# A causal attention kernel: the run-time loop over sequences written out, with constant waits

## The chip, the cores and the metric

The kernel runs on one core of one Trainium2 chip. The metric is the device time of one execution in microseconds, the median of several runs. Five engines work side by side, each with an instruction stream of its own: PE (TensorE, matrix multiplies), DVE (VectorE), ACT (ScalarE), POOL (GpSimd) and SP (SyncE, which here only issues DMAs). They meet in counting semaphores: an instruction adds to one when it is done, and another engine waits until it has reached a value.

## What is computed

The input x has 16 sequences of 512 rows of 512 numbers. The reference, cut to what matters:

```python
xn = ln(x, g_norm)
q = (xn @ Wq).reshape(b, n, 16, 64).transpose(0, 2, 1, 3)
k, v = split(xn @ Wkv, 64)                    # one k and v for all heads
k = concat([cond[0], k]); v = concat([cond[1], v])
q = l2norm(q) * q_scale; k = l2norm(k) * k_scale
sim = einsum('bhid,bjd->bhij', q, k) * 8.0 + attn_bias
sim = where(causal or masked, -max, sim)
out = einsum('bhij,bjd->bhid', softmax(sim), v)
return x + ln(out @ Wout, g_out)
```

The bias comes from a small network over relative positions and is made once, ahead of the sequences.

## The kernel before, in words

A tile is 128 rows of a sequence: four tiles (j = 0 to 3) in each of 16 sequences (b), 64 in all, numbered T = 4b + j. A tile has 16 heads, and one `step(b, j, h)` of each engine is the engine's share of the work at head h of tile j. A head's scores span (j + 1) x 128 keys, so tiles grow with j. The stages of different tiles overlap: while tile T goes through its heads (scores on PE at L450 and L451, bias and maximum on DVE at L751, exponentials on ACT at L563), PE transposes the probabilities of eight heads ago (L417), multiplies them by v nine heads ago in groups of four (L432), projects the queries and keys of tile T + 1, and projects the output of tile T - 1. POOL scales the probabilities by the reciprocal of the sums (L819). The order on every engine is written out by hand in `step`; nothing is scheduled at run time except by the semaphores.

`run(eng, step)` (L202) drives all five engines. It writes out two start-up tiles and the four tiles of sequence 0 in a straight line. Then it opens a run-time loop, `eng.Fori(1, B - 1)`, at L208, whose body is the four tiles of one sequence and which each engine goes through 14 times, for sequences 1 to 14. After it the four tiles of sequence 15 and one tile of run-out follow, again in a straight line. The same `step` makes all three parts. Where b is a Python number, a wait has a constant value. Inside the loop b is a register, and each value of a wait is worked out from it (`need`, L179, whose wait is L182). `need_apart` (L185) is `need` with, in the loop alone, an added semaphore instruction after the wait (`eng.sem_inc(passed, 1)`, L189). It stands at nine places of SP's work for a sequence, at 72 of DVE's (one for each of the 64 heads, at L751, and two in each tile) and at four of POOL's. Nobody waits for `passed`.

`real` says whether a tile exists at the ends of the range and is always true for a register b; `where` turns a tile offset into a sequence and a tile number.

Of the kernel before, what the change touches and what calls it, by code (L numbers as in the profile page):

```python
# [22 lines left out]
def cond_attention_kernel(nc, x, cond, mask, g_norm, wq, wkv, q_scale, k_scale, null_bias,  # L23
# [7 lines left out]
    B, S, D = x.shape  # L31
    NT = S // P
# [32 lines left out]
    with ctx:  # L65
# [76 lines left out]
        o_st_done, o_mv_done, o_ve_done, z_done, y_done = sem("o_st_done"), sem("o_mv_done"), sem("o_ve_done"), sem("z_done"), sem("y_done")  # L142
        x_rs_done, rnorm_done, null_s_done, neg_null_s_done = sem("x_rs_done"), sem("rnorm_done"), sem("null_s_done"), sem("neg_null_s_done")
        scaled, null_p_done, v_copied, o_rs_done = sem("scaled"), sem("null_p_done"), sem("v_copied"), sem("o_rs_done")
        passed = sem("passed")
        null_pT_hi = sem("null_pT_hi")

        dma_wq, dma_wout, dma_wkv, dma_small, dma_mlp = sem("dma_wq"), sem("dma_wout"), sem("dma_wkv"), sem("dma_small"), sem("dma_mlp")
# [29 lines left out]

        def need(eng, semaphore, value):  # L179

            if not isinstance(value, int) or value > 0:
                eng.wait_ge(semaphore, value)  # L182

        def need_apart(eng, semaphore, value):


            need(eng, semaphore, value)
            if not isinstance(value, int):
                eng.sem_inc(passed, 1)  # L189

        def tile_of(b, j):
            return b * NT + j

        def real(b, j, offset=0):

            return not isinstance(b, int) or 0 <= b * NT + j + offset < TILES

        def where(b, j, offset):

# [2 lines left out]
        def run(eng, step):  # L202


            for t in range(-2, NT):
                for h in range(H):
                    step(t // NT, t % NT, h)
            with eng.Fori(1, B - 1) as b:  # L208
                for j in range(NT):
                    for h in range(H):  # L210
                        step(b, j, h)
            for t in range((B - 1) * NT, B * NT + 1):
                for h in range(H):
                    step(t // NT, t % NT, h)

# [23 lines left out]
        @block.sync  # L239
        def _(sp):  # L240
            def bcast(ap, n=P):
                return ap.partition_broadcast(n)

            sp.dma_start(g_norm_c[:], g_norm.rearrange("(c p) -> p c", p=P), allow_slow_non_contiguous=True).then_inc(dma_small, 16)
            sp.dma_start(k_null, bcast(cond[0, :])).then_inc(dma_small, 16)
            sp.dma_start(qk_tmp[:, 0, :], bcast(q_scale)).then_inc(dma_small, 16)
            sp.dma_start(qk_tmp[:, 1, :], bcast(k_scale)).then_inc(dma_small, 16)
            for i in range(2):
                sp.dma_start(v_null[i * DH:(i + 1) * DH, :], cond[1, :].rearrange("(p a) -> p a", a=1)).then_inc(dma_small, 16)
            sp.dma_start(neg_null_bias[:], bcast(null_bias)).then_inc(dma_small, 16)  # L250
            sp.dma_start(b2_c[:], b2.rearrange("(p a) -> p a", a=1)).then_inc(dma_small, 16)
            sp.dma_start(g_out_b[:], bcast(g_out)).then_inc(dma_small, 16)

            for place, w in ((mlp_w0, w0[0, :]), (mlp_b[0], b0), (mlp_g[0], g0), (mlp_b[1], b1), (mlp_g[1], g1)):
                sp.dma_start(place, bcast(w)).then_inc(dma_mlp, 16)
            sp.dma_start(mlp_w1, w1.rearrange("(c p) n -> p c n", p=P)).then_inc(dma_mlp, 16)
            sp.dma_start(w2_sb[:], w2.rearrange("(c p) n -> p c n", p=P)).then_inc(dma_mlp, 16)
            sp.dma_start(wq_stage, wq.rearrange("(c p) n -> p c n", p=P)).then_inc(dma_wq, 16)
            sp.dma_start(wkv_f[:, :, 0:2 * DH], wkv.rearrange("(c p) n -> p c n", p=P)).then_inc(dma_wkv, 16)
            sp.dma_start(wout_stage, wout.rearrange("(c p) n -> p c n", p=P)).then_inc(dma_wout, 16)  # L260
            sp.dma_start(x_in[:, 0, :], x_v[0, 0]).then_inc(x_loaded[0], 16)

            sp.wait_ge(table_ready, 1)
            sp.wait_ge(table_tail, 1)
            sp.dma_start(table_dram, table).then_inc(table_stored, 16)
            sp.wait_ge(table_stored, 16)
            sp.wait_ge(dve_staged, 3)
            sp.wait_ge(wqh_made, DC)
            sp.wait_ge(woh_made, 1)
            sp.wait_ge(null_w_made, 1)  # L270
            for i in range(4):
                hs = H // 4
                src = bass.AP(table_dram.tensor, i * hs * TW, [[1, P], [TW, hs], [1, S]])
                sp.dma_start(probs[:, i * hs:(i + 1) * hs, :], src).then_inc(table_back[i], 16)

            def step(b, j, h):
                if h == 0 and real(b, j, 3):
                    bb, jj = where(b, j, 3)
                    need_apart(sp, y_done, tile_of(bb, jj) - 4 + 1)
                    sp.dma_start(x_in[:, jj, :], x_v[bb, jj]).then_inc(x_loaded[jj], 16)  # L280
                if h == 14 and j == 2 and real(b, j, 2):
                    need_apart(sp, kTl_ready, tile_of(b, j) + 2)
                    sp.dma_start(mask_u8[:], bcast(mask[b + 1, :])).then_inc(mask_loaded, 16)
                if h == H - 1 and real(b, j, -1):
                    bb, jj = where(b, j, -1)
                    need_apart(sp, y_done, tile_of(bb, jj) + 1)
                    sp.dma_start(out_v[bb, jj], y[:, jj % 2, :]).then_inc(y_stored[jj % 2], 16)

            run(sp, step)
            for i in range(2):  # L290
                sp.wait_ge(y_stored[i], 16 * TILES // 2)
# [282 lines left out]
        def _(dve):  # L574
# [76 lines left out]
            def step(b, j, h):  # L651
# [66 lines left out]
                if real(b, j, 2):  # L718
                    lb, lj = where(b, j, 2)
                    L = tile_of(lb, lj)  # L720
                    if h == STATS_AT:
                        need(dve, x_loaded[lj], 16 * (lb + 1))
                        nc.vector.bn_stats(x_st[:], x_in[:, lj, :]).then_inc(x_st_done, 1)
                        need_apart(dve, x_st_done, L + 1)
                        nc.vector.bn_aggr(x_mv[:], x_st[:]).then_inc(x_mv_done, 1)
                        need(dve, x_mv_done, L + 1)
                        nc.vector.tensor_scalar(x_ve[:], x_mv[:, 1:2], LN_EPS, None, ALU.add).then_inc(x_ve_done, 1)
                    if h == X_NORM_AT:
                        need(dve, x_rs_done, L + 1)
                        need(dve, xT_made, L)  # L730
                        nc.vector.tensor_scalar(x_norm[:], x_in[:, lj, :], x_mv[:, 0:1], x_rs[:], ALU.subtract, ALU.mult).then_inc(x_norm_done, 1)
                ob, oj = where(b, j, -1)
                O = tile_of(ob, oj)
                if real(b, j, -1) and h == FINISH_AT:
                    need(dve, out_made, O + 1)
                    nc.vector.bn_stats(o_st[:], m1[:]).then_inc(o_st_done, 1)
                    need_apart(dve, o_st_done, O + 1)
                    nc.vector.bn_aggr(o_mv[:], o_st[:]).then_inc(o_mv_done, 1)
                    need(dve, o_mv_done, O + 1)
                    nc.vector.tensor_scalar(o_ve[:], o_mv[:, 1:2], LN_EPS, None, ALU.add).then_inc(o_ve_done, 1)  # L740
# [4 lines left out]
                if real(b, j):  # L745
                    T, n = tile_of(b, j), (j + 1) * P
                    if h == 0:
                        need(dve, neg_null_s_done, T + 1)
                    need(dve, scores_made, T * H + h + 1)
                    need_apart(dve, pT_made, (T - 1) * H + h + 1)  # L750
                    nc.vector.tensor_tensor_reduce(out=probs[:, h, 0:n], in0=score_bank[(j * H + h) % SR][:, 0:n],  # L751
                                                   in1=bias[:, h, S - n:S], scale=-1.0,
                                                   scalar=neg_null_s[:, j % 2, h:h + 1], op0=ALU.add, op1=ALU.min,
                                                   accum_out=neg_max[:, j % 2, h:h + 1]).then_inc(biased, 1)
                    if h % QUAD == QUAD - 1:
                        q = slice(h - QUAD + 1, h + 1)
                        need(dve, biased, T * H + h + 1)
                        nc.vector.tensor_tensor(null_d[:, j % 2, q], neg_max[:, j % 2, q], neg_null_s[:, j % 2, q], ALU.subtract).then_inc(null_d_done, 1)
# [7 lines left out]
                    need(dve, den_done, Q + 1)  # L766
                    nc.vector.reciprocal(rden[:, qj % 2, q], den[:, qj % 2, q]).then_inc(rden_done, 1)  # L767

                at_end = isinstance(b, int) and tile_of(b, j) == TILES and h == H - 1
                if at_end or (h == Y_AT % H and real(b, j, -1 - Y_AT // H)):  # L770
                    ob, oj = (B - 1, NT - 1) if at_end else where(b, j, -1 - Y_AT // H)
                    O = tile_of(ob, oj)
# [8 lines left out]
        def _(pool):  # L781
# [20 lines left out]
            def step(b, j, h):  # L802
# [30 lines left out]
                if real(b, j) and h == (3 if j else 10):  # L833
                    T = tile_of(b, j)
                    if j == 0:
                        need(pool, pv_made, T * 4)
                    need_apart(pool, kv_copied, T + 1)
                    nc.gpsimd.tensor_copy(v[:, j, :], kv[:, j % 2, DH:2 * DH]).then_inc(v_copied, 1)
                if up and h == Q_DONE[1] + 2:
                    need(pool, kv_copied, U + 1)  # L840
# [41 lines left out]
```

## Time and profile before

| what | before |
|---|---|
| median of 3 runs | 2298.34 us (2298.14 to 2299.81) |
| span of the profiled execution | 2295.6 us |
| instructions in the span | 48570 |
| PE busy | 2068.4 us (90%) |
| DVE busy | 1801.9 us (78%) |
| ACT busy | 1341.5 us (58%) |
| POOL busy | 1227.2 us (53%) |

The profile is of one execution. Its own time is not given beside its span; the median of the runs is 2.7 us above the span, and that is taken as what lies around it. "Busy" counts the engine's own work. The branches, register operations, semaphore instructions and waits of its sequencer are not in it, but they have rows in the view of a source line, under the sequencer's names (PEldq, DVEq, ACTq, POOLq, SPq).

### The profile page before, as it was taken

What the parts mean: (1) busy time and instruction counts of PE and PEld (TensorE: products, weight loads), DVE (VectorE), ACT (ScalarE), POOL (GpSimd) and SP (SyncE); (2) the same over time, 40 slices, a digit from 0 to 9 for tenths busy, and PEclk for the clock granted to TensorE, in tenths of its full rate; (3) what the DMA queues carried; (4) which work ended last, traced back from release to release, by engine and by line L of the source; (5) the groups of instructions that cost most, each with busy time, mean ns of one, the idle gap of its engine ahead of it and who ended that gap; (6) DMA issues with size and microseconds to landing.
All of it is one profiled execution on the core that took longest, in us unless ns stands there. A gap on an engine that the chain in (4) does not pass through costs nothing.

```text
span 2295.6 us, 48570 instructions
## 1 busy us (share of the span) xinstructions
PE 2068.4 (90%) x12600; PEld 1575.9 (69%) x12600; DVE 1801.9 (78%) x5399; ACT 1341.5 (58%) x4101; POOL 1227.2 (53%) x1552
## 2 busy tenths in 40 slices
PE   4589999999999999899999989999998999999997
PEld 1367777767767777677767767776776767777775
DVE  6478887877878788787878878787887878878785
ACT  2166565656656666565656656565665656656564
POOL 0055565565555556555555646555555555655553
PEclk9799999999999999999999999999999999999999
DMA  4200000000000000000000000000000000000000
GB/s 130 89 1 21 20 11 22 20 12 20 21 12 20 22 20 12 20 21 12 20 15 17 21 21 11 22 20 13 20 21 12 20 22 20 12 20 21 11 15 15
DMA packets 28513, 49.82 MB, mean 22 GB/s; under 512 B 4369, under 2 KB 6929, under 8 KB 28193
## 3 DMA queue, kind: packets, MB, share of 16 engines
q1 hardware_dynamic: 28192, 46.07, 6.2%
q8 instruction: 138, 2.26, 0.4%
q14 instruction: 183, 1.49, 0.2%
HBM read 29.24 MB, written 16.82 MB: 20 GB/s over the span
## 4 chain that ended last, share of the span: by engine, by line
PE 66%; issue 12%; DVE 11%; POOL 8%; DMA 1%; ACT 1%; SPq 1%; DVEq 1%; POOLq 0%; ACTq 0%
PE bank L432 12%; PE bank L339 10%; PE bank L341 9%; PE bank L340 9%; PE bank L417 8%; PE bank L450 6%; POOL probs L819 5%; PE bank L451 5%; DVE probs L751 4%; PE bank L392 3%; POOL rnorm L809 2%; DVE xT_l L236 1%; DVE probs L676 1%; DVE q_norm L716 1%; DVE q_l L236 1%
## 5 line engine op out<-in xcount | busy, mean ns | idle before, releaser
L563 ACT ACTIVATE probs<-probs,neg_max 128x512 f32<-128x512 f32 (+3 forms) x1024 | 575.8, 562 | 620.4 <-DVE neg_max L751 607.1
L751 DVE CUSTOM_DVE_ANT_0 probs<-bank,bias,neg_null_s 128x512 f32<-128x512 f32 (+3 forms) x1024 | 557.8, 545 | 312.1 <-PE bank L451 197.4
L819 POOL TENSOR_TENSOR probs<-probs,rden 128x1024 f32<-128x1024 f32 (+3 forms) x512 | 647.8, 1287 | 0.0
L417 PE MATMUL bank<-ident,probs 128*128 128x128 f32 x2560 | 458.2, 277 | 59.5 <-issue 36.2
L816 POOL TENSOR_TENSOR null_p<-null_e,rden 128x12 f32<-128x12 f32 x256 | 53.9, 210 | 751.7 <-DVE rden L767 751.6
L417 PEld LDWEIGHTS bank<-ident,probs 128*128 128x128 f32 x2560 | 316.0, 141 | 131.3 <-issue 95.1
L432 PE MATMUL bank<-probs,v 128*64 128x256 f32 x2560 | 347.4, 402 | 28.4 <-issue 28.4
L504 ACT ACTIVATE probs<-bank 128x512 f32<-128x512 f32 (+3 forms) x512 | 217.4, 425 | 202.8 <-PE bank L432 195.1
L450 PE MATMUL bank<-k_hl,q_hh 128*128 128x256 f32 (+2 forms) x768 | 297.6, 388 | 0.0
L432 PEld LDWEIGHTS bank<-probs,v 128*64 128x64 f32 x2560 | 171.3, 141 | 155.8 <-issue 106.7
L809 POOL TENSOR_TENSOR rnorm<-norm2c,neg_half 128x8 f32<-128x8 f32 x128 | 219.4, 1714 | 77.8 <-DVE norm2c L684 77.8
L451 PE MATMUL bank<-k_hm,q_l 128*128 128x256 f32 (+2 forms) x768 | 259.8, 338 | 0.0
L676 DVE COPY probs<-bank 128x512 f32<-128x512 f32 (+3 forms) x512 | 245.1, 479 | 1.8 <-PE bank L417 1.7
L339 PE MATMUL bank<-wq_h,xT_h 128*128 128x512 f32 x512 | 224.5, 438 | 5.9 <-DVE null_pT L236 5.5
L339 PE MATMUL bank<-wo_h,oT_h 128*128 128x512 f32 x512 | 228.4, 446 | 0.0
L236 DVE TENSOR_TENSOR q_l<-bank,q_hh 64x512 fp32r<-64x512 f32 x256 | 173.9, 679 | 46.7 <-issue 41.9
L450 PEld LDWEIGHTS bank<-k_hl,q_hh 128*128 128x128 f32 x768 | 144.7, 188 | 88.5 <-issue 68.5
L340 PE MATMUL bank<-wq_l,xT_h 128*128 128x512 f32 x512 | 203.1, 397 | 0.0
L341 PE MATMUL bank<-wq_h,xT_l 128*128 128x512 f32 x512 | 203.1, 397 | 0.0
L341 PE MATMUL bank<-wo_h,oT_l 128*128 128x512 f32 x512 | 201.6, 394 | 0.0
L340 PE MATMUL bank<-wo_l,oT_h 128*128 128x512 f32 x512 | 201.2, 393 | 0.0
L563 ACT ACTIVATION_READ_ACCUMULATOR probs<-probs,neg_max 128x1 f32 x1024 | 191.9, 187 | 0.0
(135 smaller groups left out, 3885.2 us busy)
## 6 DMA issues: line engine op xcount, KB each, us to landing
x_in<-in_x SPq DMA_DIRECT2D x64, 256.0 KB, 2.8
out<-y SPq DMA_DIRECT2D x64, 256.0 KB, 2.7
probs<-bias_table SPq DMA_DIRECT2D x4, 1024.0 KB, 9.5
probs<-in_L_cond_Wq SPq DMA_DIRECT2D x1, 2048.0 KB, 13.2
probs<-in_L_cond_Wout SPq DMA_DIRECT2D x1, 2048.0 KB, 14.9
bias<-in_L_cond_w SPq DMA_DIRECT2D x1, 1024.0 KB, 9.0
mask_u<-in_mask_BxS_bf SPq DMA_DIRECT2D x16, 64.0 KB, 2.9
bias<-in_L_cond_b SPq DMA_DIRECT2D x2, 256.0 KB, 6.1
```

The source lines that it names most:

```text
L339: nc.tensor.matmul(dst, a_h, b_h, start=first, stop=False)
L340: nc.tensor.matmul(dst, a_h, b_l, start=False, stop=False)
L341: return nc.tensor.matmul(dst, a_l, b_h, start=False, stop=last)
L417: last = nc.tensor.transpose(pT_bank[hh % 2][:, k * P:(k + 1) * P], probs[:, hh, k * P:(k + 1) * P], ident[:])
L432: last = nc.tensor.matmul(o_bank[i * DH:(i + 1) * DH, 0:2 * P], v[:, k, :], probs[:, TR + i:TR + PR:2, k * P:(k + 1) * P], start=(k == 0), ...
L450: nc.tensor.matmul(bank[:, 0:n], q_hh[:, h, :], hl, start=True, stop=False)
L451: nc.tensor.matmul(bank[:, 0:n], q_l1[:, h, :], hm, start=False, stop=True).then_inc(scores_made, 1)
L563: nc.scalar.activation(probs[:, e, 0:n], probs[:, e, 0:n], ACT.Exp, bias=neg_max[:, ej % 2, e:e + 1], scale=-1.0, accum_out=sums[:, ej % 2 ...
L676: nc.vector.tensor_copy(probs[:, TR + hh % PR, 0:n], pT_bank[1][:, 0:n]).then_inc(pT_odd, 1)
L751: nc.vector.tensor_tensor_reduce(out=probs[:, h, 0:n], in0=score_bank[(j * H + h) % SR][:, 0:n], in1=bias[:, h, S - n:S], scale=-1.0, scal ...
L809: nc.gpsimd.tensor_tensor(rnorm[:, uj % 2, part], norm2c[:, uj % 2, part], neg_half[:, 0:8], ALU.pow).then_inc(rnorm_done, 1)
L819: nc.gpsimd.tensor_tensor(probs[:, lo:lo + 2, 0:n], probs[:, lo:lo + 2, 0:n], rden[:, qj % 2, lo:lo + 2].unsqueeze(2).to_broadcast([P, 2, ...
```

## The change

All steps of all engines are written out: one Python loop over the tiles from -2 to 64 takes the place of the two written-out parts and of the run-time loop between them. Every b is then a number, so each wait has a constant value, the register arithmetic for it is gone, and with it the added semaphore instruction: `need_apart` becomes `need`, and the semaphore `passed` goes. The instructions that do work, their order on each engine, their buffers and the values that are waited for stay as they are. The program holds the steps of 14 sequences in place of one.

```diff
-        passed = sem("passed")
...
         def need(eng, semaphore, value):
-            if not isinstance(value, int) or value > 0:
+            if value > 0:
                 eng.wait_ge(semaphore, value)
-        def need_apart(eng, semaphore, value):
-            need(eng, semaphore, value)
-            if not isinstance(value, int):
-                eng.sem_inc(passed, 1)
...
         def real(b, j, offset=0):
-            return not isinstance(b, int) or 0 <= b * NT + j + offset < TILES
+            return 0 <= b * NT + j + offset < TILES
...
         def run(eng, step):
-            for t in range(-2, NT):
-                for h in range(H):
-                    step(t // NT, t % NT, h)
-            with eng.Fori(1, B - 1) as b:
-                for j in range(NT):
-                    for h in range(H):
-                        step(b, j, h)
-            for t in range((B - 1) * NT, B * NT + 1):
+            for t in range(-2, TILES + 1):
                 for h in range(H):
                     step(t // NT, t % NT, h)
...
-                    need_apart(sp, y_done, tile_of(bb, jj) - 4 + 1)
+                    need(sp, y_done, tile_of(bb, jj) - 4 + 1)
...
-                    need_apart(dve, pT_made, (T - 1) * H + h + 1)
+                    need(dve, pT_made, (T - 1) * H + h + 1)
...
-                at_end = isinstance(b, int) and tile_of(b, j) == TILES and h == H - 1
+                at_end = tile_of(b, j) == TILES and h == H - 1
```

The other places of `need_apart` (two more on SP, two more on DVE, one on POOL) change in the same way.

## Rows read from the trace of the kernel before

**Rows 1.** The page: span, busy time by engine, chain that ended last.

```profile
span 2295.6 us, 48570 instructions
PE 2068.4 (90%) x12600; PEld 1575.9 (69%) x12600; DVE 1801.9 (78%) x5399; ACT 1341.5 (58%) x4101; POOL 1227.2 (53%) x1552
...
PE 66%; issue 12%; DVE 11%; POOL 8%; DMA 1%; ACT 1%; SPq 1%; DVEq 1%; POOLq 0%; ACTq 0%
```

**Rows 2.** Timeline of DVE: first head of tiles 2 to 8, 59 to 63 (start, duration).

```profile
175.37 0.60 DVE L751 CUSTOM_DVE_ANT_0 probs<-bank,bias,neg_null_s 128x384 f32<-128x384 f32 x1
...
208.70 0.73 DVE L751 CUSTOM_DVE_ANT_0 probs<-bank,bias,neg_null_s 128x512 f32<-128x512 f32 x1
...
246.28 0.33 DVE L751 CUSTOM_DVE_ANT_0 probs<-bank,bias,neg_null_s 128x128 f32<-128x128 f32 x1
...
277.62 0.47 DVE L751 CUSTOM_DVE_ANT_0 probs<-bank,bias,neg_null_s 128x256 f32<-128x256 f32 x1
...
306.88 0.60 DVE L751 CUSTOM_DVE_ANT_0 probs<-bank,bias,neg_null_s 128x384 f32<-128x384 f32 x1
...
340.56 0.73 DVE L751 CUSTOM_DVE_ANT_0 probs<-bank,bias,neg_null_s 128x512 f32<-128x512 f32 x1
...
381.69 0.33 DVE L751 CUSTOM_DVE_ANT_0 probs<-bank,bias,neg_null_s 128x128 f32<-128x128 f32 x1
...
2108.44 0.73 DVE L751 CUSTOM_DVE_ANT_0 probs<-bank,bias,neg_null_s 128x512 f32<-128x512 f32 x1
...
2146.37 0.33 DVE L751 CUSTOM_DVE_ANT_0 probs<-bank,bias,neg_null_s 128x128 f32<-128x128 f32 x1
...
2177.24 0.47 DVE L751 CUSTOM_DVE_ANT_0 probs<-bank,bias,neg_null_s 128x256 f32<-128x256 f32 x1
...
2205.94 0.60 DVE L751 CUSTOM_DVE_ANT_0 probs<-bank,bias,neg_null_s 128x384 f32<-128x384 f32 x1
...
2239.26 0.73 DVE L751 CUSTOM_DVE_ANT_0 probs<-bank,bias,neg_null_s 128x512 f32<-128x512 f32 x1
```

**Rows 3.** View of source line L208, the loop: count, duration ns min/median/max, first, last.

```profile
L208 PEldq COMPARE_BRANCH  x14: 76/3693/3957, 373.7 to 2141.6; - x14
...
L208 DVEq COMPARE_BRANCH  x14: 60/68/68, 377.8 to 2145.7; - x14
```

**Rows 4.** The waits: engine, line, waited for: us in total, times, longest.

```profile
DVE q_l L236 <- issue: 41.9, 13, 3.5
...
PE bank L417 <- issue: 36.2, 13, 3.1
```

**Rows 5.** Timeline of PE: v products after the first and the second back edge.

```profile
378.45 1.95 PE L432 MATMUL bank<-probs,v 128*64 128x256 f32 x16
...
513.30 3.60 PE L432 MATMUL bank<-probs,v 128*64 128x256 f32 x16
```

**Rows 6.** Windows: busy us of PE, PEld, DVE, ACT, POOL; granted clock; DMA.

```profile
375.00:382.00 7.00, 3.97 (x32) 2.85 (x32) 3.55 (x12) 2.42 (x8) 1.52 (x3) 1.00 0.02 6
510.00:518.00 8.00, 5.56 (x33) 3.30 (x31) 4.10 (x12) 3.07 (x9) 1.90 (x3) 0.79 0.03 8
```

**Rows 7.** View of source lines L182 and L189, the waits: columns as in rows 3.

```profile
L182 PEldq ALU_OP  x1736: 32/32/42, 241.6 to 2141.4; - x193
L182 DVEq ALU_OP  x1484: 40/40/52, 245.7 to 2144.1; - x186
L182 ACTq ALU_OP  x1330: 35/35/38, 246.7 to 2142.6; - x190
...
L189 DVEq EVENT_SEMAPHORE  x1008: 21/50/50, 246.1 to 2144.2; - x168
```

**Rows 8.** The page's DMA queues for instructions: packets, MB, share of 16 engines.

```profile
q8 instruction: 138, 2.26, 0.4%
q14 instruction: 183, 1.49, 0.2%
```

More of the change, by code:

```diff
@@ L278, in step @@
                     bb, jj = where(b, j, 3)
-                    need_apart(sp, y_done, tile_of(bb, jj) - 4 + 1)
+                    need(sp, y_done, tile_of(bb, jj) - 4 + 1)
                     sp.dma_start(x_in[:, jj, :], x_v[bb, jj]).then_inc(x_loaded[jj], 16)
                 if h == 14 and j == 2 and real(b, j, 2):
-                    need_apart(sp, kTl_ready, tile_of(b, j) + 2)
+                    need(sp, kTl_ready, tile_of(b, j) + 2)
                     sp.dma_start(mask_u8[:], bcast(mask[b + 1, :])).then_inc(mask_loaded, 16)
@@ L285, in step @@
                     bb, jj = where(b, j, -1)
-                    need_apart(sp, y_done, tile_of(bb, jj) + 1)
+                    need(sp, y_done, tile_of(bb, jj) + 1)
                     sp.dma_start(out_v[bb, jj], y[:, jj % 2, :]).then_inc(y_stored[jj % 2], 16)
@@ L723, in step @@
                         nc.vector.bn_stats(x_st[:], x_in[:, lj, :]).then_inc(x_st_done, 1)
-                        need_apart(dve, x_st_done, L + 1)
+                        need(dve, x_st_done, L + 1)
                         nc.vector.bn_aggr(x_mv[:], x_st[:]).then_inc(x_mv_done, 1)
@@ L736, in step @@
                     nc.vector.bn_stats(o_st[:], m1[:]).then_inc(o_st_done, 1)
-                    need_apart(dve, o_st_done, O + 1)
+                    need(dve, o_st_done, O + 1)
                     nc.vector.bn_aggr(o_mv[:], o_st[:]).then_inc(o_mv_done, 1)
@@ L836, in step @@
                         need(pool, pv_made, T * 4)
-                    need_apart(pool, kv_copied, T + 1)
+                    need(pool, kv_copied, T + 1)
                     nc.gpsimd.tensor_copy(v[:, j, :], kv[:, j % 2, DH:2 * DH]).then_inc(v_copied, 1)
```

## The prediction, made blind

> **What bounds the kernel now.** I read the page first. PE is busy nine tenths of the span and holds two thirds of the chain that ended last [rows 1], so PE's order of work sets the end. The second entry of that chain is "issue", 12%: an engine ran late and nothing in the profile held it back. Such time is the sequencer's, and the change touches only the sequencers, so I asked where it lies. The straight pieces that the kernel already has are the yardstick: sequences 0 and 15 are written out with constant waits, exactly as the change would write out the 14 between them. So I next read the timeline of DVE at one fixed point, the first head of each tile, which gives the length of each tile in both forms [rows 2]. Then I read the loop's own line, the waits for "issue" [rows 3, 4], and what PE does on both sides of a back edge [rows 5, 6].
>
> The lengths, from differences of starts in [rows 2]:
>
> - tile j = 0: in the loop 277.62 - 246.28 = 31.34, straight (tile 60) 2177.24 - 2146.37 = 30.87
> - tile j = 1: in the loop 306.88 - 277.62 = 29.26, straight (tile 61) 28.70
> - tile j = 2: in the loop 33.68, straight 33.33 (tile 2; tile 62, 2205.94 to 2239.26, has 33.32)
> - tile j = 3 without a back edge behind it: in the loop 2146.37 - 2108.44 = 37.93 (tile 59, the loop's exit), straight 246.28 - 208.70 = 37.58 (tile 3)
> - tile j = 3 with the first back edge behind it: 381.69 - 340.56 = 41.13.
>
> **The back edges.** A pass of the loop without its edge is 31.34 + 29.26 + 33.68 + 37.93 = 132.21 us. Fourteen of them are 1850.9, and the loop lasts 2146.37 - 246.28 = 1900.1, so its 13 taken back edges hold 49.2 us, 3.78 each. The rows of the line name the cause. PE's branch lasts 3.69 us in the median and 0.076 where it is shortest [rows 3], and PE sits idle 13 times before its transposes at L417, 36.2 us in all; DVE sits idle 13 times, 41.9 us in all, before the first work of its next pass [rows 4]. Thirteen is the number of taken edges. DVE's stall comes after PE's, not beside it: its own branch is reached at 377.8, when PE's, from 373.7, is done. That is why an edge costs more than either stall and less than their sum, 6.0 (36.2 / 13 + 41.9 / 13). The rest overlaps with work that was queued. At some edges a third thing is added. After the first edge the two groups of v products take 1.95 us, after the second 3.60 [rows 5]. The granted clock of the stretch around the first is 1.00, around the second 0.79 [rows 6]: it has fallen from the 2.4 GHz level for part of it, behind PE's idle time, and the tail of the edge runs on it. This is inside the 3.78 and goes with it.
>
> The Trainium skill, "Runtime: NRT & Kernel Launch", section "Instruction fetch mechanics", says why a branch can be so long: instructions are prefetched in sequence only, and a taken branch to code outside the small window waits until its block has been fetched by DMA. The trace agrees as far as it shows the branch's duration of 3.69 us.
>
> What takes the edge's place is the step from tile 3 to tile 4 as the kernel has it straight: with all of it, that tile lasts 37.58 us, and no wait of that size for "issue" stands in a straight piece, since all 13 are used up by the edges [rows 4]. Removed: 49.2 us.
>
> **The registers.** In the loop PE works out 1736 values of waits, DVE 1484, ACT 1330, and DVE issues 1008 added semaphore instructions [rows 7]; for a pass that is 124, 106, 95 and 72. Bounds on what they cost: nothing, if the sequencers run ahead of their engines all the time; at most, on DVE, 106 x 40 ns + 72 x 50 ns = 7.8 us a pass, if they never do. The tiles themselves decide between the two: 0.47 + 0.56 + 0.35 + 0.35 = 1.73 us a pass, near the lower end, because a sequencer runs ahead of an engine that has work queued and only a chain that has run dry sees it. I take 1.73, in 14 passes 24.2 us. ACT's share is not on the path, nor are SP's and POOL's: their engines wait for DVE most of the time.
>
> The loop's entry and exit fall inside the straight tile 3 and the loop's tile 59, so their few register operations are in the numbers already, to about 0.1 us each.
>
> **What is added.** The program holds 14 sequences in place of one. Does the fetch of code then cost more? The instruction queues moved 2.26 + 1.49 = 3.75 MB in the span [rows 8]. The span holds 48570 instructions [rows 1], so that is 77 bytes fetched for each executed: the code of the loop is already fetched anew in each pass, and the straight program executes fewer instructions, so I expect less traffic, not more. It is on DMA queues that are busy 0.6% of the time. I cost it at nothing. The cover for it is the sequential fetch ahead of the sequencers, which the loop's body already relies on for a whole pass. If that cover were gone, each stall would have the price of an edge, 3.78 us. No DMA of data is moved past another, and SP issues its transfers in the same order. No wait is added.
>
> **The sum.** A straight sequence is 30.87 + 28.70 + 33.33 + 37.58 = 130.48 us, 14 of them 1826.7. The loop took 1900.1. The difference is 73.4 us (49.2 + 24.2). The profiled span would go from 2295.6 to 2222.2; the median of the runs lies 2.7 above the span, so from 2298.3 to **2225 us**, 3.2% less. What stays next is PE's own work, back to back, with DVE's bias step and POOL's scaling a little behind it.
>
> Its own range: each straight tile was measured once or twice. I allow 0.55 us a sequence (a tile j = 0 as long as the loop's adds 0.47), so 7.7 us: 2217 to 2233.
>
> **Rivals.**
>
> 1. *The edges go, the register cost stays.* The tiles of sequences 0 and 15 might be short for another reason, such as less to do at the ends. Then only 49.2 us are won: 2249. For it: tiles 62 and 63 load no x. Against: tile 2 has all its work and is as short as tile 62, so such ends do not matter there. Chance 0.06 for 2233 to 2255.
> 2. *More is won.* Engines that no longer drift apart at the edges could recover further; the tile behind an edge starts with other intervals than the straight one. At most some 1 us a sequence: 2211. Chance 0.05 for below 2217.
> 3. *The branch is cheap, and the stall comes from elsewhere.* If the stall belonged to the turn of the sequence (k of a new sequence, its mask), it would stay, and the register part alone would give 2298.3 - 24.2 = 2274; if it grew by what the registers give back, no change. Against it: the turns from sequence 0 to 1 and from 14 to 15 have the same work and last 37.58 and 37.93, and the duration is on the branch's row [rows 3]. Chances 0.02 for 2255 to 2293 and 0.03 for no change.
>    The Trainium skill, "Advanced Engine Details and Errata", section "Control Flow Timing", gives a compare-and-branch about 108 ns; by that, 13 edges would be 1.4 us and the edge part of the sum nearly nothing. The rows differ: 3.69 us on PE, though 0.068 on DVE, whose time goes as "issue" behind the branch.
> 4. *Slower.* Straight code is not fetched ahead fast enough over a long stretch, and new stalls appear where an engine goes through its instructions fastest. Each has an edge's price, so it decides from 73.4 / 3.78 = 19.4 stalls on, 1.4 a sequence; at 2 a sequence the 28 cost 105.8 and the time is 2331. For it: no straight stretch of before is longer than a few tiles, and a pass of PE issues about 12600 x 2 / 16 = 1575 multiplies and weight loads. Against it: the body of the loop is itself a straight stretch of that length, read from its start in each pass, and has no such stall inside: PE's and DVE's waits for "issue" of that length are the 13 of the edges [rows 4]. Chance 0.04.
>
> **How the numbers follow.** The forecast of 2217 to 2233 has 0.80; the rivals have 0.06, 0.05, 0.05 and 0.04. The range of 2213 to 2241 holds the forecast, most of the second rival and a part of the first, about 0.87. I don't make it narrower, since the tiles' spread is the only thing that bounds it. A measurement of this kernel tells changes from about 0.2% on. Faster by more has 0.93, within it 0.03, slower 0.04.
>
> **What would show it.** The rows of L208 and L189 and the register operations of L182 are gone, and so are the 13 waits for "issue" at L417 and L236. Tile lengths repeat 30.9, 28.7, 33.3, 37.6 in all sequences, and the step over a turn is level. The granted clock is 1.00 at each turn. The instruction queues move no more than 3.75 MB. I am wrong if waits for "issue" above 1 us appear inside tiles, or if the tiles in the middle stay at the loop's lengths.

## The result

The changed kernel takes 2228.63 us (median of 4 runs, 2227.9 to 2229.77), the kernel before 2298.24 on the same chips: a ratio of 0.9700 with a 95% interval of 0.9686 to 0.9714, 3.0% less. The prediction was 2225, in a range of 2213 to 2241. Of 73.4 us that it took off, 69.6 came.

The page of the changed kernel, with the lines that answer to [rows 1, 8]:

```profile
span 2226.1 us, 42723 instructions
...
PE 2044.3 (92%) x12600; PEld 1569.7 (71%) x12600; DVE 1807.4 (81%) x5399; ACT 1337.6 (60%) x4101; POOL 1222.6 (55%) x1552
...
q8 instruction: 107, 1.75, 0.3%
q14 instruction: 120, 0.98, 0.2%
...
PE 68%; DVE 22%; issue 7%; DMA 1%; POOL 1%; SPq 1%; ACT 1%; DVEq 0%; POOLq 0%; ACTq 0%
```

The instructions that do work are the same in number. Of the others there are 5847 fewer on balance (48570 - 42723): the register operations and increments are gone, while waits that had shared an instruction with them now have rows of their own. "Issue" falls from 12% of the chain to 7%, and the queues that fetch code move 2.73 MB in place of 3.75, although the program is longer.

The timeline of DVE, first head of each tile (L751 of before is L736 now): sequence 1, the turn to sequence 2, and the turn to sequence 15, beside [rows 2].

```profile
246.02 0.33 DVE L736 CUSTOM_DVE_ANT_0 probs<-bank,bias,neg_null_s 128x128 f32<-128x128 f32 x1
...
277.27 0.47 DVE L736 CUSTOM_DVE_ANT_0 probs<-bank,bias,neg_null_s 128x256 f32<-128x256 f32 x1
...
305.97 0.60 DVE L736 CUSTOM_DVE_ANT_0 probs<-bank,bias,neg_null_s 128x384 f32<-128x384 f32 x1
...
339.33 0.73 DVE L736 CUSTOM_DVE_ANT_0 probs<-bank,bias,neg_null_s 128x512 f32<-128x512 f32 x1
...
376.75 0.33 DVE L736 CUSTOM_DVE_ANT_0 probs<-bank,bias,neg_null_s 128x128 f32<-128x128 f32 x1
...
2076.22 0.33 DVE L736 CUSTOM_DVE_ANT_0 probs<-bank,bias,neg_null_s 128x128 f32<-128x128 f32 x1
```

The tiles last 31.25, 28.70, 33.36 and 37.42 us, 130.73 a sequence, and all 14 sequences agree within 0.12 us. They take 2076.22 - 246.02 = 1830.2 us where the loop took 1900.1, so 69.9 us of the difference lie in this stretch; the spans differ by 69.4, so the rest of the program is longer by 0.5. A pass of the loop without its edge was 132.21, so 14 x 1.48 = 20.7 us came from inside the tiles and 49.2 from the 13 edges.

The waits of PE in the changed kernel have no row of 13 waits for "issue" at its transposes any more (L417 of before, L402 now); those at the v products (L417 now) are short. In its waits DVE has no row for "issue" of that size either. The granted clock is 1.00 from 160 to 2180 us, all turns included.

```profile
PE bank L417 <- issue: 23.1, 51, 0.8
...
PE bank L402 <- ACT probs L489: 13.1, 36, 1.3
```

### The profile page after: what moved, and what is told of

Same layout as the page of the kernel before. It is cut to its first block, busy times and chain, and to the rows that moved or that the text cites. A ratio compares the mean times of both kernels' runs of the same rounds, so it can differ in the third digit from the quotient of the medians.

```text
span 2226.1 us, 42723 instructions
## 1 busy us (share of the span) xinstructions
PE 2044.3 (92%) x12600; PEld 1569.7 (71%) x12600; DVE 1807.4 (81%) x5399; ACT 1337.6 (60%) x4101; POOL 1222.6 (55%) x1552
## 4 chain that ended last, share of the span: by engine, by line
PE 68%; DVE 22%; issue 7%; DMA 1%; POOL 1%; SPq 1%; ACT 1%; DVEq 0%; POOLq 0%; ACTq 0%
PE bank L324 11%; PE bank L326 11%; PE bank L325 11%; PE bank L417 10%; PE bank L402 8%; PE bank L435 6%; DVE probs L736 5%; PE bank L436 5%; DVE q_l L221 3%; PE bank L377 3%; DVE q_norm L701 2%; DVE y L728 2%; DVE probs L661 2%; DVE xT_l L221 2%; DVE o_st L721 2%
## 5 line engine op out<-in xcount | busy, mean ns | idle before, releaser
L736 DVE CUSTOM_DVE_ANT_0 probs<-bank,bias,neg_null_s 128x512 f32<-128x512 f32 (+3 forms) x1024 | 557.0, 544 | 282.7 <-PE bank L436 273.9
L402 PE MATMUL bank<-ident,probs 128*128 128x128 f32 x2560 | 455.9, 276 | 22.0 <-ACT probs L489 13.1
L402 PEld LDWEIGHTS bank<-ident,probs 128*128 128x128 f32 x2560 | 316.0, 141 | 91.1 <-issue 52.6
L417 PE MATMUL bank<-probs,v 128*64 128x256 f32 x2560 | 334.2, 390 | 23.2 <-issue 23.1
L417 PEld LDWEIGHTS bank<-probs,v 128*64 128x64 f32 x2560 | 166.3, 136 | 144.6 <-issue 92.8
L701 DVE TENSOR_TENSOR q_norm<-q_raw,rnorm 128x256 f32<-128x256 f32 x256 | 201.3, 786 | 0.0
```

What stands on the lines that cost most here:

```text
L402: last = nc.tensor.transpose(pT_bank[hh % 2][:, k * P:(k + 1) * P], probs[:, hh, k * P:(k + 1) * P], ident[:])
L417: last = nc.tensor.matmul(o_bank[i * DH:(i + 1) * DH, 0:2 * P], v[:, k, :], probs[:, TR + i:TR + PR:2, k * P:(k + 1) * P], start=(k == 0), ...
L701: nc.vector.tensor_tensor(q_norm[:, slot, 0, :], q_raw[:, 4 * i * DH:4 * (i + 1) * DH].rearrange("p (a d) -> p a d", d=DH), rnorm[:, vj % ...
```

## The experiments

Tile lengths below come from the same row of DVE's timeline in each run. "The changed kernel" was timed again beside two of the runs (the last experiment).

**What an edge costs: half as many.** The loop's body holds two sequences.

```diff
-            with eng.Fori(1, B - 1) as b:
-                for j in range(NT):
-                    for h in range(H):
-                        step(b, j, h)
+            with eng.Fori(1, B - 2, 2) as b:
+                for s in range(2):
+                    for j in range(NT):
+                        for h in range(H):
+                            step(b + s, j, h)
```

> The kernel before with two sequences written out in the loop's body, so 7 passes and 6 taken back edges in place of 13. Theory (the cost goes by taken edges, 3.78 us each): 7 x 3.78 = 26.5 us less, 2271.8; the turns inside the body last as long as straight ones (a tile j = 3 of about 37.9 us). Rival (a longer body makes an edge dearer, because more code lies between the branch and its target): each edge above 5 us and the time above 2279. Rival (the turn stalls): no change, 2298.

Measured: 2270.4 us, ratio 0.9877 (0.9861 to 0.9894). The row of the branch on PE in this run:

```profile
L208 PEldq COMPARE_BRANCH  x7: 76/3614/3813, 506.6 to 2114.9; - x7
```

Six taken branches and the final one in place of 13 and one, each as long as before. The turns inside the body last 37.85 to 37.89 us, those over an edge 41.0 to 42.0. Both rivals fall: the cost goes by taken edges, and the turn of a sequence does not stall.

**Is a taken branch dear as such?** In the changed kernel, a loop of two passes around one semaphore instruction at each of 14 turns, on every engine.

```diff
             for t in range(-2, TILES + 1):
+                if t % NT == 0 and NT <= t < (B - 1) * NT:
+                    with eng.Fori(0, 2):
+                        eng.sem_inc(passed, 1)
```

> The changed kernel with, on every engine at each of 14 turns of a sequence, a run-time loop of two passes whose body is one semaphore instruction: a taken branch to code that has just run. Theory (an edge is long because its target has to be fetched anew): a taken branch of this kind costs tenths of a microsecond, 14 of them at most 7 us, so 2229 to 2236, and the taken branches' rows stand below 0.3 us on PE. Rival (a taken branch as such costs PE 3.7 us): 14 x 3.78 = 53 us more, 2282.

Measured: 2231.0 us, ratio 0.9704 (0.9688 to 0.972). Each turn has a taken branch on each engine, and the sequence lasts 130.93 in place of 130.73 us. The branches' rows:

```profile
L200 PEldq COMPARE_BRANCH  x28: 76/142/357, 244.1 to 1946.8; - x28
...
L200 DVEq COMPARE_BRANCH  x28: 50/53/74, 248.1 to 1950.6; - x28
```

At most 0.36 us on PE, against a median of 3.69 in [rows 3], for the same instruction. What makes the difference is how far back it goes.

**How far back?** In the changed kernel, loops of three passes behind the work of each engine, with 100, 400 and 1600 waits written in the body, all of them long fulfilled.

```diff
             run(dve, step)
+            for n in (100, 400, 1600):
+                with dve.Fori(0, 3):
+                    for _ in range(n):
+                        dve.wait_ge(ident_made, 2)
```

> The changed kernel with three run-time loops behind the work of each engine, of 3 passes each, whose bodies are 100, 400 and 1600 instructions that do nothing (waits that are fulfilled). Its time means nothing; the branches' rows are read. Theory (a taken branch is long where its target has to be fetched): with 100 instructions it stays below 0.3 us on all engines, with 1600 it or the gap behind it reaches about 3 us on DVE, ACT, POOL and SP. Rival (a branch has a price of its own): the same duration at all lengths. The Trainium skill, Runtime: NRT & Kernel Launch, section Instruction fetch mechanics, gives 512 instructions of memory for most engines and 2048 for PE; by that PE's stays short even at 1600 and the others' only at 100, and perhaps 400.

On DVE, the waits of all three loops, then the start of the loop of 1600 and its three branches:

```profile
L778 DVEq EVENT_SEMAPHORE  x3150: 21/50/50, 2223.6 to 2547.0; - x197
...
L776 DVEq MOVE  x1: 36/36/36, 2299.9 to 2299.9; - x1
...
L776 DVEq COMPARE_BRANCH  x1: 56/56/56, 2380.5 to 2380.5; - x1
...
L776 DVEq COMPARE_BRANCH  x1: 63/63/63, 2463.9 to 2463.9; - x1
...
L776 DVEq COMPARE_BRANCH  x1: 55/55/55, 2547.2 to 2547.2; - x1
```

The first row says how long the loops really were. It has 3150 waits, three times 1050 and not three times 2100: each record holds two waits, and so it is on all five engines. The bodies were 50, 200 and 800 instructions, half of what the expectation says.

The pass lengths are differences between these rows. The first pass of the longest loop, which is reached without a jump, lasts 80.6 us, the second and third, behind a taken branch, 83.4 and 83.3. So the stall is about 2.7 us, and the branch's own row of 0.06 us does not hold it; it comes behind the branch. In the same way ACT's passes last 63.1, 65.6 and 65.5, POOL's 71.2, 74.0 and 73.6, SP's 51.0, 54.2 and 54.0. With 50 and with 200 instructions no pass behind a taken branch is longer than the first by more than 0.3 us on any engine. PE has no stall even with 800: 87.1, 86.6 and 86.6 us, branches of 0.21 us. The theory holds, and its rival falls: the same taken branch costs some tenths of a microsecond or 2.7 us by the length of the body.

The kernels with loops narrow this down. By the rows between two branches, a pass of the kernel before has 1816 instructions on PE (multiplies and weight loads counted apart), 599 on DVE, 438 on ACT, 162 on POOL and 47 on SP. PE, DVE and ACT stall at each edge; POOL and SP do not. With two sequences in a pass POOL has 318, and it stalls as well. POOL's branch and the first instruction of its next pass, in the kernel before and in the loop of two sequences:

```profile
L208 POOLq COMPARE_BRANCH  x1: 50/50/50, 376.4 to 376.4; - x1
L208 POOLq FUSED_REGOPS  x1: 78/78/78, 376.7 to 376.7; - x1
```

```profile
L208 POOLq COMPARE_BRANCH  x1: 50/50/50, 509.2 to 509.2; - x1
L208 POOLq FUSED_REGOPS  x1: 78/78/78, 511.8 to 511.8; - x1
```

So on POOL what can be jumped back over ends between 200 and 318 instructions, on PE between 800 and 1816; ACT stalls from 438 at the latest. The Trainium skill, "Runtime: NRT & Kernel Launch", section "Instruction fetch mechanics", gives a memory of 512 instructions for most engines and 2048 for PE. The three lengths of this run agree with it, but POOL's 318, ACT's 438 and PE's 1816 would all fit, and they stall. The measurement decides: less can be jumped back over than the memory is said to hold.

That code is fetched at an edge can be seen directly. In each of the 13 edges of the kernel before, a packet of 16 KB on the instruction queue q8 starts 0.9 to 1.6 us after the start of PE's branch and is through before the branch ends; two packets of 8 KB on q14 start 1.0 to 1.4 us after DVE's, whose branch and ACT's are 0.1 to 0.2 us apart. The two runs that follow show whose queues they are.

**Whose stall counts: PE alone straight.** Only PE's stream is written out; the others keep the loop.

```diff
-        def run(eng, step):
+        def run(eng, step, straight=False):
+            if straight:
+                for t in range(-2, TILES + 1):
+                    for h in range(H):
+                        step(t // NT, t % NT, h)
+                return
...
-            run(pe, step)
+            run(pe, step, True)
```

> The kernel before with PE's stream alone written out; DVE, ACT, POOL and SP keep their loop, their edges and their added increments. Theory, as the trace of before now reads: at the first edge DVE reaches its branch 37.2 us after the start of tile 3, hardly later than in a straight turn, although PE has been standing for 3.7 us; so the two stalls lie beside each other, DVE's 3.2 us alone makes the 3.3 us of that edge, and PE's adds only the low clock behind it, the rest of the mean of 3.78. Then PE's part wins 13 x 0.6 = 8 us: 2290 (2286 to 2294), and the tile j = 3 with an edge lasts 41.1 us each time. Rival, as the prediction put it (the stalls come one after the other and overlap only in part): well over 1 us an edge goes, below 2280.

Measured: 2305.3 us, ratio 1.0045 (1.003 to 1.006): slower than before, and outside both expectations. The timeline of PE behind the first edge shows two things, and the windows of the same place the clock (columns as in [rows 6]).

```profile
378.70 0.28 PE L454 MATMUL bank<-k_first,q_l 128*128 128x128 f32 x1
381.42 0.63 PE L420 MATMUL bank<-ident,probs 128*128 128x128 f32 x4 [2.44 <-ACT probs L507]
...
383.76 0.47 PE L342 MATMUL bank<-wk_h,xT_h 128*128 128x144 f32 x1
384.03 0.41 PE L343 MATMUL bank<-wk_l,xT_h 128*128 128x144 f32 x1
```

```profile
381.00:389.00 8.00, 7.43 (x39) 6.81 (x41) 6.19 (x20) 5.08 (x20) 4.67 (x4) 0.60 0.01 2
```

The waits of ACT and DVE in this run:

```profile
DVE q_l L239 <- issue: 38.2, 13, 3.1
...
ACT probs L507 <- issue: 29.1, 13, 2.4
```

Behind the fifth edge of this run PE waits as long, but the clock does not fall:

```profile
926.80 0.63 PE L420 MATMUL bank<-ident,probs 128*128 128x128 f32 x4 [2.43 <-ACT probs L507]
```

```profile
924.00:932.00 8.00, 4.50 (x37) 3.83 (x35) 5.95 (x19) 4.95 (x18) 4.65 (x4) 1.00 0.01 3
```

PE no longer stalls, and then waits 2.44 us for ACT, which has a stall of its own, as DVE has. The tile with an edge still lasts 40.8 us. Behind the first such wait the clock falls to the 1.2 GHz level for several microseconds (0.60 on average in the window), now in the middle of PE's dense projection of the next tile, where a product of 144 columns takes 0.41 us in place of 0.28; in 8 of 13 passes this makes the tile j = 0 about 33.0 us in place of 31.4. The edge costs 3.97 us in this trace, which is of the fastest of six executions; the median is 5.1 us longer, 0.4 an edge. My own expectation, that PE's stall carried the clock's part and took it with it, falls: the low clock also comes behind an idle time that ACT causes. It does not come behind each one. The granted clock has a low stretch at 12 of the 13 edges of this run, all but the fifth, and at 10 of 13 in the kernel before, where PE is idle for 2.4 to 3.1 us; what decides it is not shown.

**All but PE straight.** The flag the other way round: SP, ACT, DVE and POOL straight, PE in its loop.

```diff
-            run(dve, step)
+            run(dve, step, True)
```

> The kernel before with DVE, ACT, POOL and SP written out and PE alone in its loop. DVE's stall and its added increments go; PE's branch of 3.7 us stays. Theory (stalls beside each other): PE's stall is then exposed by itself, 13 x (3.0 to 3.8) us on top of the changed kernel: 2268 to 2278, with the clock still falling behind some edges. Rival (PE's stall is hidden by the work that is queued, and DVE's is the one that counts): 2229 to 2240.

Measured: 2261.3 us, ratio 0.9853 (0.9836 to 0.987). It falls between the two expectations. The edge costs 2.86 us: 1861.4 us for the 14 sequences, less 14 x 130.3 (a sequence without an edge), is 37.2, in 13 edges. Nine edges make the tile 39.6 to 40.1 us, four 41.2 to 41.5, with the clock at 0.79 in the window of the first of these. So PE's stall alone is worth 2.9, the others' alone (DVE's and ACT's) 4.0, and both together 3.8. They lie beside each other: with DVE's and ACT's gone the edge is 0.9 us cheaper, with PE's gone no cheaper, and to win most of it all must go. The low clock comes at 4 of the 13 edges here.

The pages' rows of the instruction queues, first of the run with PE alone straight, then of this one:

```profile
q8 instruction: 107, 1.75, 0.3%
q14 instruction: 182, 1.49, 0.2%
```

```profile
q8 instruction: 138, 2.26, 0.4%
q14 instruction: 120, 0.98, 0.1%
```

With PE straight q8 moves the 107 packets of the changed kernel, with PE in its loop the 138 of the kernel before; q14 does the same with the other engines' code. So q8 brings PE's code, and its packet inside PE's long branch is PE's fetch.

**The price of the added increments.** The changed kernel with the added semaphore instruction kept in sequences 1 to 14.

```diff
+        def need_apart(eng, semaphore, value, b):
+            need(eng, semaphore, value)
+            if 1 <= b < B - 1:
+                eng.sem_inc(passed, 1)
...
                     need(dve, scores_made, T * H + h + 1)
-                    need(dve, pT_made, (T - 1) * H + h + 1)
+                    need_apart(dve, pT_made, (T - 1) * H + h + 1, b)
```

> The changed kernel with the added semaphore instruction kept at all places of need_apart in sequences 1 to 14 (DVE 72, SP 9, POOL 4 a sequence), so that of the register part only these come back. If they are the whole of the register part, a sequence grows from 130.73 to 132.2 us and the time to 2229 + 21 = 2250. If the arithmetic on PE and DVE is the cost, nothing comes back: 2229. The bound from above is 72 x 50 ns = 3.6 us a sequence, 2279. I expect a third of it: 2231 to 2240.

Measured: 2246.6 us, ratio 0.9778 (0.9761 to 0.9794); its row for the increments on DVE is that of [rows 7] again:

```profile
L188 DVEq EVENT_SEMAPHORE  x1008: 21/50/490, 245.3 to 2093.9; - x168
```

A sequence lasts 132.15 us in most cases, against 130.73 without the increments and 132.21 for a pass of the loop without its edge, whose waits are also worked out in registers. The increments are 1.42 of the 1.48 us (the medians of the times give them 17.9 us in all, the tiles 19.9), and some 5800 register operations at L182 are worth 0.06 a sequence beside them, nothing that can be measured. The run with all but PE straight agrees for PE's share: its last sequence, with PE still working out its waits, lasts 130.3 us. My guess, a third of the bound, was too low; the first case was right. The loop without the increments was not tried, so what the arithmetic would cost by itself is open.

The increment is more than one instruction that does nothing. The waits on DVE in the changed kernel and in this run:

```profile
L181 DVEq EVENT_SEMAPHORE  x2090: 21/21/559, 116.5 to 2222.8; - x190
```

```profile
L182 DVEq EVENT_SEMAPHORE  x1250: 21/21/558, 116.9 to 2241.0; - x179
```

840 waits have no row of their own any more. In the trace's records of the changed kernel, `pT_made` is waited for by a row of its own, and `scores_made`, the wait that comes last (273.9 us in 352 idle times of DVE), by the bias instruction itself. Here the increment carries both waits, in 50 ns in place of 21, and the bias instruction carries none. DVE's sequencer has only 12 instructions more a sequence ((1250 + 1008 - 2090) / 14). What was added stands between the end of the wait for the scores and the instruction on the path.

**Where the increment stands.** The same increments, ahead of the wait of `need_apart`. At the 64 heads that is the wait for `pT_made` alone: the one for `scores_made` stands a line above `need_apart`, and so still ahead of the increment.

```diff
         def need_apart(eng, semaphore, value, b):
-            need(eng, semaphore, value)
             if 1 <= b < B - 1:
                 eng.sem_inc(passed, 1)
+            need(eng, semaphore, value)
```

> The changed kernel with the added increment at the same places as in the run that kept them (2246.6), but ahead of the wait in place of behind it. The number of instructions is the same; what changes is whether the increment stands between the end of the wait and the instruction that waited. Theory (the increment counts where a chain has run dry and DVE waits: behind the wait it delays each such instruction, ahead of it it is done while DVE has nothing to do): most of the 18 us go, 2229 to 2234. Rival (each added instruction costs DVE's sequencer its time wherever it stands): 2246.

Measured: 2240.8 us, ratio 0.9754 (0.9738 to 0.9771), 131.5 us a sequence. It lies between the two expectations, and it does not decide between them, since the increment was not moved out from behind the wait that counts. The row of the increments:

```profile
L187 DVEq EVENT_SEMAPHORE  x1008: 21/21/559, 247.4 to 2086.0; - x168
```

By the trace's records the increment now carries the wait for `scores_made`, in 21 ns, and the bias instruction the one for `pT_made`. Of 1.42 us a sequence, 0.65 go with the change from an increment of 50 ns with two waits to one of 21 ns with one, and 0.77 stay. What an increment ahead of both waits would cost was not measured.

**Loops of one pass.**

```diff
-            with eng.Fori(1, B - 1) as b:
-                for j in range(NT):
-                    for h in range(H):
-                        step(b, j, h)
+            for s in range(1, B - 1):
+                with eng.Fori(s, s + 1) as b:
+                    for j in range(NT):
+                        for h in range(H):
+                            step(b, j, h)
```

> The kernel before, its loop of 14 passes replaced by 14 loops of one pass each: no taken back edge is left, while b is still a register, so the register work for the waits and the added semaphore instructions stay. Theory (the two parts of the sum add up): the 13 edges' 49.2 us go from 2298.3 and the registers' part stays, so 2249; each loop's own few operations (78 ns, 32 ns and a branch of 76 ns on PE that is not taken) add at most 0.2 us each, 2.6 in all, so 2249 to 2252. Tiles inside a loop last 29.26 (j = 1) and 33.68 (j = 2), as in the kernel before. Rival (the registers are what makes an edge long, or the turn of the sequence itself stalls): the time stays above 2275.

Measured: 2225.8 us, ratio 0.9681 (0.9665 to 0.9697), far below 2249. The trace says why: there is no row at L189 and no register operation at L182. With a single value b was made a constant, so this is not the run I meant. It is the changed kernel with one branch that is not taken at each turn of each engine, and it is no slower for it. Behind the first turn its tiles give 130.4 to 130.6 us a sequence, mostly 130.45 to 130.5, where the changed kernel has 130.73, and its tile j = 0 lasts 30.84, the 30.87 that the prediction took from tile 60.

**What those 0.25 us are.** Just behind the turn, the timelines of DVE and POOL in the changed kernel:

```profile
378.98 0.69 DVE L221 TENSOR_TENSOR xT_l<-bank,xT_h 128x512 fp32r<-128x512 f32 x1
379.58 2.09 DVE L701 TENSOR_TENSOR q_norm<-q_raw,rnorm 128x256 f32<-128x256 f32 x1
...
381.86 0.68 DVE L221 TENSOR_TENSOR q_l<-bank,q_hh 64x512 fp32r<-64x512 f32 x1
```

```profile
377.63 3.75 POOL L804 TENSOR_TENSOR probs<-probs,rden 128x1024 f32<-128x1024 f32 x2
381.34 0.80 POOL L813 TENSOR_TENSOR q_norm<-q_raw,rnorm 128x256 f32<-128x256 f32 x1
```

and in the loops of one pass:

```profile
511.79 0.68 DVE L237 TENSOR_TENSOR xT_l<-bank,xT_h 128x512 fp32r<-128x512 f32 x1
512.39 0.41 DVE L717 TENSOR_TENSOR q_norm<-q_raw,rnorm 128x256 f32<-128x256 f32 x1
```

```profile
510.61 3.94 POOL L820 TENSOR_TENSOR probs<-probs,rden 128x1024 f32<-128x1024 f32 x2
```

DVE's scaling of queries reads two tensors in SBUF, and so does each of POOL's two products. With the first of them begun at 377.63, DVE comes 1.95 us later, just after the second has begun, and its instruction lasts 2.09 us, until 0.3 us after POOL's second product is through. In the other run it comes 1.78 us after POOL's start, at the seam between the two, and takes 0.41; POOL's second product lasts 2.09 there in place of 1.89. Behind it stand q_l on DVE and, for q_l, PE's transposes, which wait 0.61 us (the timeline of PE, changed kernel):

```profile
382.68 0.63 PE L377 MATMUL bank<-ident,q_norm 128*128 128x128 f32 x4 [0.61 <-DVE q_l L221]
```

Moving that instruction away should win it back:

```diff
-                    if h == NORM_AT[i] and real(b, j, NORM_TILE[i]):
+                    if h == (3 if i == 3 else NORM_AT[i]) and real(b, j, NORM_TILE[i]):
```

> The changed kernel with DVE's scaling of the queries' last group (L701, group 3) moved from head 2 to head 3 in every tile; POOL's own copy of that work stays at head 2. In the changed kernel this instruction lasts 2.08 us at each turn of a sequence and 1.46 us in tiles j = 3, beside 0.43 in the median, while POOL is inside one of its long products (L804). Theory (DVE, with two inputs in SBUF, is held until POOL's instruction has ended): a head later POOL is done, the instruction lasts below 0.8 us at the turn, and the tile j = 0 falls from 31.25 to about 30.8, as it is where a branch of the loop had shifted DVE: 14 x 0.4 = 6 us less, 2223, and something more from tiles j = 3, down to 2216. Rival (the long instruction fills time in which DVE would wait anyway): 2227 to 2231. Rival (PE's transposes at head 4 now wait for it): slower than 2231.

Measured: 2230.0 us, ratio 0.9701 (0.9688 to 0.9715), against 2230.8 for the changed kernel on the same chip. No gain. The long instruction is gone (0.65 us at the turn), the tile j = 0 is 31.12, but the tile j = 2 grew by 0.2 and the sequence is 130.73 again. PE's row says what took its place:

```profile
384.61 0.66 PE L377 MATMUL bank<-ident,q_norm 128*128 128x128 f32 x4 [0.43 <-DVE q_norm L701]
```

The transposes now wait for the moved instruction itself. With group 2 moved from head 14 to 15 as well (`(10, 11, 15, 3)[i]`):

> As the run before, and with group 2 of the same work moved from head 14 to head 15 as well, where it lasts 1.57 us in tiles j = 2 of the changed kernel. If this stood on the path, up to 1.1 us a sequence goes as well: 2205 to 2216. If the time after it is DVE's slack, no difference to the run before within 2 us.

Measured: 2226.0 us, ratio 0.969 (0.9677 to 0.9703). No scaling lasts over 0.86 us any more, where 46 lasted 1.45 us and more in the changed kernel; a sequence lasts 130.6 us. By the tiles 14 x 0.13 = 1.8 us are won, not the 15 and more expected if it all stood on the path: most of the time that DVE is held was slack. The changed kernel beside them:

> The changed kernel once more, for a comparison on the same chip with the two runs before: 2228.6, within 3 us.

Measured: 2230.8 us (2226.3 to 2231.2), ratio 0.9704 (0.969 to 0.9717), sequences of 130.7 us. The intervals of this kernel, of the loops of one pass and of the last variant overlap, so neither is shown to be faster by the times alone; the tiles show 3 and 2 us.

## Why the prediction was right, point by point

- **The yardstick held.** Sequences 0 and 15 were taken as a measure of the other 14, tile by tile: 28.70, 33.33 and 37.58 were foreseen for j = 1 to 3, 28.70, 33.36 and 37.42 came. That gave the size to 5% without a price for a single instruction.
- **The back edges were worth 49.2 us, as written,** and the cause named (the branch's target has to be fetched) is shown by three runs and by the queues: the cost goes by the number of taken edges, a taken branch over one instruction costs tenths of a microsecond, the stall appears with the length of the loop, and at each edge a packet of code is fetched inside PE's branch. The working names PE and DVE; ACT, which it leaves out, stalls too, 2.6 to 3.2 us between its branch and its next instruction.
- **"DVE's stall comes after PE's, not beside it" was wrong.** That step explained why an edge costs 3.78 and not 3.2. DVE's branch does come when PE's is done, but PE's absence had hardly delayed DVE up to there: each engine reaches its own branch with work still queued from the others. Each side alone costs 2.9 or 4.0 us, so they overlap nearly fully. The low clock comes with either side alone, at 4 and at 12 of 13 edges. The sum did not rest on the step.
- **The register part had the right size and the wrong name.** 24.2 us were foreseen, 20.7 came (14 x 1.48). Nearly all of it, 1.42 of 1.48, comes with the added semaphore instructions, 72 of 85 a sequence on DVE; the arithmetic that I put first in the list costs nothing that can be measured beside them. The price itself was taken from the tiles and needed neither.
- **The term that was mis-sized is the straight tile j = 0:** 30.87 us taken, 31.25 measured, 14 x 0.38 = 5.3 us. Tile j = 3 gave 0.15 back, 2.1 us, and the rest is some hundredths. It was measured once, behind the loop's exit, where a branch on each engine shifts DVE a little against POOL. The loops of one pass and the short taken branches show the same: with a branch at each turn it is 30.84 and 30.8. Why the shift is worth 0.4 us is shown in part only: with the long scaling moved away, 0.13 of it goes.
- **The rivals.** Edges gone and register cost staying (2249) didn't happen, nor did a stall that belongs to the turn. The slower case, code that isn't fetched in time over a long straight stretch, has no trace: no wait for "issue" beyond the short ones that were there, and 1.02 MB less code is fetched, in 94 fewer packets.

## What to carry to other kernels

Where a kernel has a run-time loop with written-out ends, its ends are the experiment already made: lay the same tile of both side by side before costing any instruction. A long loop pays its back edge side by side on each engine whose pass is long enough, here PE, DVE and ACT, so freeing one engine may win nothing, or lose when the idle time then falls in front of dense work on a slow clock. Instructions that only keep others apart cost time where they stand between the wait that ends last and the instruction on the path behind it. And count a test loop's instructions in the trace before trusting its length: here half were merged away.

## What the runs showed that I had not expected

- The stall behind a taken branch is recorded in two ways: on PE inside the branch's own row (3.69 us), on the other engines behind a branch of 0.04 to 0.07 us, as "issue" before the next work or not at all. POOL's pass of 162 instructions has none (0.2 us from branch to next instruction), its pass of 318 has 2.5 to 2.8 us.
- One engine's stall taken away made the kernel slower (2305.3 against 2296.9 us beside it), through the clock: 0.60 for 8 us in PE's densest work behind the first edge, and a longer tile j = 0 behind 8 of the 13.
- DVE's product of two SBUF tensors takes 0.41 us in the seam between two of POOL's long products and 2.09 when it comes 0.17 us later in relation to them.
- Two waits in a row became one instruction on every engine (3150 rows for 6300 waits written).
- In a loop of one pass the loop's variable was made a constant, but its branch stayed in the program.
